# A fused patch-embedding, attention and routed-expert kernel: the attention stage reordered on TensorE and VectorE, and two of its fp32 products computed as three products of rounded parts

## The diff under test

Six things are done. On TensorE, probs times v of an image moves from the end of its step to the next step, behind the scores; all four masks move behind the sums; the v projection moves behind the transposes of the probabilities. On VectorE, the copy of the third group of transposed probabilities moves behind the logits copy and the aggregation of the second layer norm's statistics. From the third image on, the v projection and the output projection are each three products of parts in the rounded type (high x high, high x low, low x high). The high parts are made by added copies on ScalarE, the low parts by added subtractions on GpSimd, for the weights once, for the activations in each step. The parts of the weights and activations use buffers that only the experts' stage used.

```diff
 # GpSimd
+            def lower_w(n, whole, up, low):
+                pool.wait_ge(wT_upper, n + 1)
+                pool.tensor_tensor(low, whole, up.bitcast(F32), ALU.subtract).then_inc(wT_split, 1)
+            def lower_xnT(n, par):
+                pool.wait_ge(xnT_upper, n - WHOLE + 1)
+                pool.wait_ge(xnT_copied, n + 1)
+                pool.wait_ge(v_ps, n - 1)
+                pool.tensor_tensor(xnT_low[:, par], xnT[:, par], xnT_up[:, par].bitcast(F32), ALU.subtract)\
+                    .then_inc(xnT_split, 1)
+            def lower_oT(b):
+                pool.wait_ge(oT_upper, b - WHOLE + 1)
+                pool.wait_ge(proj_ps, b)
+                pool.tensor_tensor(oT_low, oT, oT_up.bitcast(F32), ALU.subtract).then_inc(oT_split, 1)
...
                 if ahead is not None:
                     pool.wait_ge(xnT_ps, s + 1)
                     normalise(ahead, par)
+                if early(s, 1):
+                    lower_w(0, w_attnT[:, :, 2 * E:3 * E], wv_up, wv_low)
+                    lower_w(1, w_projT, wp_up, wp_low)
+                if n is not None and not early(n, WHOLE):
+                    lower_xnT(n, 1 - par)
+                if b is not None and not early(b, WHOLE):
+                    lower_oT(b)
...
                 if isinstance(s, int) and s == B:
...
 # ScalarE
+                if not early(n, WHOLE):
+                    act.activation(xnT_up[:, par], source, ACT.Copy).then_inc(xnT_upper, 1)
...
+            def upper_oT(b):
+                act.wait_ge(o_done, b + 1)
+                act.wait_ge(proj_ps, b)
+                act.activation(oT_up, oT, ACT.Copy).then_inc(oT_upper, 1)
...
+                if b is not None and not early(b, WHOLE):
+                    upper_oT(b)
                 if f is not None:
                     exponentiate(0)
...
 # TensorE
+                terms = ((xnT_up, wv_up), (xnT_up, wv_low), (xnT_low, wv_up))
+                for i, (x_part, w_part) in enumerate(terms):
+                    for k in range(EC):
+                        ins = pe.matmul(V[0:T, 0:E], x_part[:, par, k, :], w_part[:, k, :],
+                                        start=(i == 0 and k == 0), stop=(i == 2 and k == EC - 1))
...
+            def project_out(b):
...
+                terms = ((oT_up, wp_up), (oT_up, wp_low), (oT_low, wp_up))
+                for i, (o_part, w_part) in enumerate(terms):
+                    if i == 2:
+                        pe.wait_ge(oT_split, b - WHOLE + 1)
+                    for k in range(EC):
+                        ins = pe.matmul(O[0:T, PROJ:PROJ + E], o_part[:, k, :], w_part[:, k, :],
+                                        start=(i == 0 and k == 0), stop=(i == 2 and k == EC - 1))
...
+                if b is not None:
+                    pe.wait_ge(v_copied, b + 1)
...
+                    for c in range(EC):
+                        for v in range(2):
+                            for j in range(PAIRS):
+                                out = O[32 * j:32 * j + 32, c * T:(c + 1) * T]
+                                ins = pe.matmul(out, v_pad[:, 1 - par, ...], probsT[:, j, c, v, :],
+                                                start=(c == 0 and v == 0), stop=(v == 1), skip_group_check=True)
+                    ins.then_inc(pv_ps, 1)
...
                 if n is not None:
                     project_qk(n, 1 - par)
+                if f is not None:
+                    probs_T(0)
                 if b is not None:
-                    pe.wait_ge(o_done, b + 1)
-                    for k in range(EC):
-                        ins = pe.matmul(O[0:T, PROJ:PROJ + E], oT[:, k, :], w_projT[:, k, :],
-                                        start=(k == 0), stop=(k == EC - 1))
-                    ins.then_inc(proj_ps, 1)
+                    project_out(b)
                 if r is not None:
                     find_logits(r)
+                if m is not None:
+                    pe.wait_ge(v_copied, f + 1)
+                    norm_T(m, par)
                 if f is not None:
-                    probs_T(0)
+                    probs_T(1)
+                    probs_T(2)
+                    probs_T(3)
                 if n is not None:
...
                     project_v(n, 1 - par)
-                if m is not None:
-                    norm_T(m, par)
                 if f is not None:
-                    probs_T(1)
-                    probs_T(2)
-                    probs_T(3)
-                    if n is not None:
-                        for g in range(NG - 1):
-                            next_mask(g)
-                    probs_copied(2)
-                    probs_copied(3)
+                    for g in range(NG):
+                        probs_copied(g)
...
                     ins.then_inc(sums_ps, 1)
-                    for c in range(EC):
...
-                    ins.then_inc(pv_ps, 1)
                     if n is not None:
-                        next_mask(NG - 1)
+                        for g in range(NG):
+                            mask(g)
 # VectorE
+                if r is not None and not choosing:
+                    keep_logits(r)
+                if b is not None:
+                    dve.bn_aggr(mv2[:, 1 - par, :], six2[:, 1 - par, :]).then_inc(ln2_stats, 1)
                 if f is not None and not routing:
                     dve.wait_ge(pT_ps, NG * f + 3)
...
                     dve.tensor_copy(probsT[:, 2, :, :, :], ...)
-                if r is not None and not choosing:
-                    keep_logits(r)
-                if b is not None:
-                    dve.bn_aggr(mv2[:, 1 - par, :], six2[:, 1 - par, :]).then_inc(ln2_stats, 1)
```

More of the change, by code:

```diff
@@ L164, in fusion_program, with halves @@
         w2_low = sb("w2_low", [128, FC, E], F32R)
+        wv_up, wp_up = w2_up[:, 0:EC, :], w2_up[:, EC:2 * EC, :]
+        wv_low, wp_low = w2_low[:, 0:EC, :], w2_low[:, EC:2 * EC, :]
+        def halves(room):
+            flat = room[:, :, :].rearrange("p c s -> p (c s)")
+            pairs = flat[:, 0:2 * EC * T].rearrange("p (s k t) -> p s k t", s=2, k=EC)
+            return pairs, flat[:, 2 * EC * T:3 * EC * T].rearrange("p (k t) -> p k t", k=EC)
+        xnT_up, oT_up = halves(act_up)
+        xnT_low, oT_low = halves(act_low)
+        WHOLE = 2
         attn_w = sb("attn_w", [128, EC * 3 * E + EC * E])
@@ L294, in fusion_program @@
         xnT_copied = sem("xnT_copied")
+        xnT_upper = sem("xnT_upper")
+        xnT_split = sem("xnT_split")
+        oT_upper = sem("oT_upper")
+        oT_split = sem("oT_split")
+        wT_upper = sem("wT_upper")
+        wT_split = sem("wT_split")
         qk_ps = sem("qk_ps")
@@ L584, in attention @@
             def attention(s, par):
-                ahead, b = entry(s + 2), entry(s - 1)
+                ahead, n, b = entry(s + 2), entry(s + 1), entry(s - 1)
                 if ahead is not None:
@@ L658, in _ @@
             act.activation(b1T[:, :], bank[6][:, 0:X * FC], ACT.Copy).then_inc(wT_copied, 1)
+            for up, whole in ((wv_up, w_attnT[:, :, 2 * E:3 * E]), (wp_up, w_projT)):
+                act.wait_ge(wT_copied, 4)
+                act.activation(up, whole, ACT.Copy).then_inc(wT_upper, 1)
             act.wait_ge(v_ones, 1)
@@ L667, in copy_xnT @@
                     act.wait_ge(v_ps, n - 1)
-                act.activation(xnT[:, par, :, :], V[:, E:E + EC * T].rearrange("p (k t) -> p k t", k=EC),
-                               ACT.Copy).then_inc(xnT_copied, 1)
+                source = V[:, E:E + EC * T].rearrange("p (k t) -> p k t", k=EC)
+                if not early(n, WHOLE):
+                    act.activation(xnT_up[:, par], source, ACT.Copy).then_inc(xnT_upper, 1)
+                act.activation(xnT[:, par, :, :], source, ACT.Copy).then_inc(xnT_copied, 1)
+            def upper_oT(b):
+                act.wait_ge(o_done, b + 1)
+                act.wait_ge(proj_ps, b)
+                act.activation(oT_up, oT, ACT.Copy).then_inc(oT_upper, 1)
             def copy_q(n):
@@ L717, in attention @@
             def attention(s, par):
-                f, n, m, r = entry(s), entry(s + 1), entry(s + 2), entry(s - 2)
+                f, n, m, b, r = entry(s), entry(s + 1), entry(s + 2), entry(s - 1), entry(s - 2)
                 def copy_pT(g, copied=pT_copied):
@@ L892, in project_v @@
             def project_v(n, par):
-                for k in range(EC):
-                    ins = pe.matmul(V[0:T, 0:E], xnT[:, par, k, :], w_attnT[:, k, 2 * E:3 * E],
-                                    start=(k == 0), stop=(k == EC - 1))
-                ins.then_inc(v_ps, 1)
+                if early(n, WHOLE):
+                    for k in range(EC):
+                        ins = pe.matmul(V[0:T, 0:E], xnT[:, par, k, :], w_attnT[:, k, 2 * E:3 * E],
+                                        start=(k == 0), stop=(k == EC - 1))
+                    ins.then_inc(v_ps, 1)
+                    return
+                pe.wait_ge(xnT_split, n - WHOLE + 1)
```

(51 more changed lines are left out.)

## The computation

```python
h = patch_embedding(x)                       # 16 images, 36 patches each, two layer norms
h = concatenate([cls + h, txt], axis=1)      # (16, 114, 256): 114 tokens an image, 256 wide
# attention, 16 heads of 16, causal
xn = layernorm(h)
q, k, v = split(xn @ w_attn.T, 3)
p = softmax(where(causal, q @ k.T * 16 ** -0.5, -inf))
h = h + (p @ v) @ w_proj.T
# routed feed-forward, 8 experts, d_ff 1024: each token goes to one
xn = layernorm(h)
probs = softmax(xn @ gate_w)
e, weight = argmax(probs), max(probs)
h = h + weight * (gelu(xn @ w1[e] + b1[e]) @ w2[e] + b2[e])
```

## The kernel as it stood

| what | value |
| --- | --- |
| median of 3 runs | 383.43 us |
| the profiled execution's own time | 382.35 us |
| its span, first to last instruction | 380.5 us |
| busy share of the span: TensorE, its weight loads, VectorE, ScalarE, GpSimd | 92%, 80%, 74%, 50%, 27% |
| mean granted TensorE clock | 0.978 |
| TensorE busy from 110 to 130 us / from 190 to 210 us | 20.00 us / 14.09 us |
| one step between two score products of the loop (118.67 to 128.44 us) | 9.77 us |
| a ScalarE copy of 128x228 (L704) | 0.36 us |
| a GpSimd subtraction of 114x256 (L551) | 0.61 us |

### Profiler output for the unedited kernel

How to read it: one execution, slowest core, us unless ns; L and a number is a source line. 1 busy time by engine, 2 the same in 40 slices (tenths; PEclk the granted TensorE clock), 3 DMA queues, 4 the chain that set the end, 5 groups by cost and what they waited for, 6 DMA issues and landing times.

```text
span 380.5 us, 9673 instructions
## 1 busy us (share of the span) xinstructions
PE 350.0 (92%) x3332; PEld 302.6 (80%) x3332; DVE 282.3 (74%) x570; ACT 192.0 (50%) x471; POOL 104.4 (27%) x176
## 2 busy tenths in 40 slices
PE   4979988898999999999994899999999999999992
PEld 2657666787888887888863699899999999999991
DVE  1865688988888888888899627438787787877860
ACT  1472255544555555555564145246575665656640
POOL 5542532122222222222000400423333424224221
PEclk9999999999999999999998599999999999999998
DMA  7572039940000000000002686954665657563100
GB/s 185 146 246 70 30 120 350 349 149 27 26 26 25 25 25 25 25 25 25 25 27 95 209 301 234 361 195 152 218 223 185 250 170 252 187 204 132 32 2 0
DMA packets 24998, 50.89 MB, mean 134 GB/s; under 512 B 2206, under 2 KB 15239, under 8 KB 24847
## 3 DMA queue, kind: packets, MB, share of 16 engines
q1 hardware_dynamic: 21351, 42.15, 33.4%
q0 software_dynamic: 2816, 7.64, 6.1%
q10 hardware_dynamic: 808, 0.79, 0.7%
HBM read 44.37 MB, written 7.21 MB: 136 GB/s over the span
## 4 chain that ended last, share of the span: by engine, by line
PE 71%; DVE 13%; DMA 5%; issue 3%; POOL 3%; ACT 3%; SPq 1%; DVEq 0%; POOLq 0%; ACTq 0%
PE bank L1069 18%; PE bank L1081 12%; PE bank L888 5%; PE bank L960 5%; DMA rows_room<-token_rows,from_row 4%; PE bank L980 4%; PE bank L900 4%; PE bank L1094 4%; PE bank L1031 4%; DVE w_ring L1450 3%; PE bank L1038 3%; DVE smax L1443 3%; ACT experts L641 3%; PE bank L894 2%; PE bank L996 2%
## 5 line engine op out<-in xcount | busy, mean ns | idle before, releaser
L1069 PE MATMUL bank<-blkT,w_ring 128*128 128x128 f32 x704 | 83.6, 278 | 0.0
L1069 PEld LDWEIGHTS bank<-blkT,w_ring 128*128 128x128 f32 x704 | 82.1, 194 | 0.2
L775 ACT ACTIVATE rows_room<-bank,b1T 128x128 f32<-128x128 f32 x176 | 49.8, 366 | 28.8 <-PE bank L1069 28.7
L730 ACT ACTIVATE w_ring<-w_ring 114x456 f32<-114x456 f32 x64 | 36.4, 582 | 33.5 <-DVE w_ring L1450 33.4
L765 ACT ACTIVATE w_up<-experts 128x1024 fp32r x34 | 34.1, 1050 | 35.5 <-PE bank L1081 32.4
L571 POOL DMA_INDIRECT rows_room<-token_rows,from_row x22 | 22.9, 1043 | 78.6 <-DVE blk_out L1595 72.5
L1443 DVE TENSOR_REDUCE smax<-bank 114x4 f32<-114x456 f32 x64 | 38.7, 625 | 3.5 <-PE bank L980 3.3
L513 POOL TENSOR_TENSOR rs<-mv,eps 114x1 f32<-114x1 f32 (+2 forms) x23 | 4.4, 190 | 132.4 <-DVE mv L1535 99.6
L1582 DVE TENSOR_TENSOR w_low<-experts,w_up 128x1024 fp32r<-128x1024 f32 x34 | 40.0, 1219 | 0.1
L1081 PE MATMUL bank<-w_up,act_up 128*128 128x256 f32 x136 | 39.9, 293 | 0.0
L1450 DVE TENSOR_TENSOR w_ring<-bank,smax 114x456 f32<-114x456 f32 x64 | 38.6, 623 | 0.0
(11 more groups left out here) (177 smaller groups left out, 644.7 us busy)
## 6 DMA issues: line engine op xcount, KB each, us to landing
w_ring<-in_L_ffn_w_dram SPq DMA_DIRECT2D x22, 1024.0 KB, 4.9
experts<-in_L_ffn_w_dram SPq DMA_DIRECT2D x8, 1024.0 KB, 12.3
token_rows<-work SPq DMA_DIRECT2D x16, 228.0 KB
experts<-in_x_dram SPq DMA_DIRECT2D x3, 576.0 KB, 7.2
rows_room<-in_txt_dram SPq DMA_DIRECT2D x1, 1232.0 KB
attn_w<-in_L_ffn_b_dram SPq DMA_DIRECT2D x1, 1024.0 KB, 8.9
experts<-in_L_tok_W_proj_dram ACTq DMA_DIRECT2D x2, 384.0 KB, 5.8
experts<-in_L_attn_w_attn_dram SPq DMA_DIRECT2D x1, 768.0 KB, 4.8
```

Of the source, the lines that this page charges most:

```text
L730: act.activation(probs[:, g, :, :], probs[:, g, :, :], ACT.Exp, scale=float(DK) ** -0.5)\
L775: ins = act.activation(actT[:, par, c, :], bank[2 * par + c // 4][:, c % 4 * 128:(c % 4 + 1) * 128], ACT.Gelu, bias=b1T[:, bass.ds(e * FC ...
L1069: ins = pe.matmul(bank[2 * par + n][:, j * 128:(j + 1) * 128], w1_now[:, slot, c, f * 128:(f + 1) * 128], blkT[:, par, c, :], start=(c == ...
```

## Expected

The prediction took most of the attention loop as bound by TensorE, with VectorE's loop close behind. It summed 383.4 - 3.9 (loop) + 2.5 (late gather) = 382.0 us, range 379.0 to 385.3 us.

## Measured

Slower: a run takes 0.76% more time than it did.

The kernel after took 385.64 us (median of 7 runs, 384.49 to 387.04) against 383.02 us for the kernel before beside it (382.07 to 383.68). The ratio is 1.0076, 95% interval 1.0053 to 1.0098: the change made the kernel slower. The two medians lie 2.6 us apart; the ratio puts it at about 2.9 us.

What follows compares the result with a forecast made beforehand.

Steps and rivals of the forecast that it cites:

- a hand-over 2.5 us longer: Step 16, gather of the experts' first block: late by 3.3 us, counted as 2.5 us with less traffic beside it.
- Most of the attention loop is bound by TensorE: Attention loop: TensorE sets the time of most of it, with VectorE's loop close behind; no size given.
- The two projections together save 0.28 us a step: Output and v projections: 0.86 us each becomes about 0.72 us as six rounded products, saving 0.28 us a step together.
- The masks no longer stand between the last transpose and the sums: Attention step: three masks took 0.77 us there when one waited for a copy; the v projection fills it with 0.72 us.
- VectorE's last copy: VectorE's order in the attention step: the copy comes 0.3 us later, counted against the savings.
- Over 15 steps about 3.9 us: Whole attention loop: each step 0.2 to 0.3 us shorter, about 3.9 us over 15 steps.
- The gather leaves 3.3 us late: Step 16, GpSimd: the last image's subtraction precedes the first block's gather, which leaves near 214.0 instead of 210.73 us.
- The strongest way to end slower: VectorE's later copy or GpSimd's work keeps the step's old length, gather costs full 3.3 us, clock low longer: about 386 us.
- Slower by over 0.3%: Whole kernel: outcome given 0.23, against 0.50 for faster by over 0.3% and 0.27 for within 0.3%.

## Looking back

### Why the prediction was wrong

The prediction was 382.0 us, with a range up to 385.3 us and faster as the likelier side. Measured were 385.64 us, 0.76% slower. The main cause: the work that feeds the rounded parts stands in front of the first gather, which left 3.3 us later and put the experts' stage 2.5 us back in the trace, and the loop that was to pay for it gained 1.3 us in all and nothing from the rounded products. With the gathers put in front again the ratio fell from 1.0076 to 1.0036, so 1.5 of about 2.9 us are shown to be the gather's; a gather 5.3 us late, and nothing else, made the kernel before 3.1 us slower; with the new order but fp32 projections there was no loss (ratio 0.9997, 0.9975 to 1.0020). Of the remaining 0.36% the trace shows where it lies (the first block's products at 1.2 GHz for longer, the fifth block's gather landing later), but not why.

The forecast was a loop 3.9 us shorter and a hand-over 2.5 us longer. In the two traces the loop is 1.26 us shorter and the hand-over 2.46 us longer, 0.59 us were lost ahead of the loop and 1.51 us behind the first block.

**"Most of the attention loop is bound by TensorE": this step failed.** The profile showed TensorE busy for 20.00 of 20 us and a chain of nothing but its products. That was read as a full engine, but a matmul that starts late is hidden there by the modelled end of the one before. In the kernel before, the load of a mask stood 0.39 us for VectorE's copy, and TensorE's row shows no gap there:

```profile
126.08 0.13 PEld L900 LDWEIGHTS bank<-mask_bf,ident_bf 114*114 114x114 bf16 x1 [0.39 <-DVE w_ring L1529]
```

With the new order the step was 9.75 us whether the output and v projections took 1.42 us (rounded) or 1.74 us (fp32). What sets it is a ring of waits through TensorE, VectorE and ScalarE. The timeline of the kernel after shows one turn of it:

```profile
118.14 1.04 PE L1059 MATMUL bank<-work 32*114 32x228 f32 x16
...
119.19 1.17 DVE L1522 TENSOR_REDUCE smax<-bank 114x4 f32<-114x456 f32 x2 [0.26 <-PE bank L1059]
...
122.74 1.16 DVE L1529 TENSOR_TENSOR w_ring<-bank,smax 114x456 f32<-114x456 f32 x2
...
123.40 1.12 ACT L782 ACTIVATE w_ring<-w_ring 114x456 f32<-114x456 f32 x2
...
123.74 1.44 PE L1043 MATMUL bank<-ident,w_ring 114*114 114x114 f32 x12
...
125.22 0.55 ACT L776 ACTIVATE w_ring<-bank 114x456 f32<-114x456 f32 x1 [0.25 <-PE bank L1043]
...
126.04 0.57 PEld L1117 LDWEIGHTS bank<-w_ring,ones_pair 114*32 114x32 f32 x16 [0.36 <-ACT w_ring L776]
...
126.98 0.98 PE L983 MATMUL bank<-mask_bf,ident_bf 114*114 114x456 bf16 x4
...
127.89 1.04 PE L1059 MATMUL bank<-work 32*114 32x228 f32 x16
```

Scores (L1059) start at 118.14 us; VectorE works without a gap from 119.19 to 123.90 us on the row maxima and subtractions; the last exponential (L782) ends at 124.52, the last transpose of the probabilities (L1043) at 125.18, ScalarE's last copy of them (L776) at 125.77; then the row sums (L1117), the masks (L983), and the next scores at 127.89 us, 9.75 us after the first. The v projection runs beside the copy, so making it shorter only lets TensorE wait: the chain of waits has 0.18 us of nothing in front of the sums. (The 0.36 us of idle weight loading there says less: 0.34 to 0.37 us stand in front of the masks and the scores too, where no copy is waited for.) With two of the four masks moved from behind the sums to in front of them, the products being the same, the step was 9.50 us, 0.25 us less.

The ring and TensorE's own work are nearly of one length, though. With fp32 projections no wait is left in TensorE's chain, and the step is 9.75 us all the same. So "bound by TensorE" was wrong for the kernel after, where TensorE had room; for the fp32 kernel the two limits lie too close together for these runs to part them.

**"The two projections together save 0.28 us a step": right as a duration, zero as time.** They took 1.42 us instead of 1.72 to 1.74 us, and the step did not follow.

**"The masks no longer stand between the last transpose and the sums", which was to give most of 0.2 to 0.3 us a step: half seen.** They went to the other side of the sums, and there they are on the ring. From sums to scores the way became 0.21 us shorter (128.44 less 126.41 us before, 127.89 less 126.07 us after), because four masks replace probs times v and one mask; from scores to sums it became 0.19 us longer (7.74 us before, 7.93 us after). VectorE's last copy, forecast 0.3 us later in its order, ended 0.13 us later behind the scores (7.48 us, before 7.35 us) and still ahead of ScalarE's. Only the first steps, with layer-norm statistics on VectorE, came up to the forecast: 0.58, 0.33 and 0.26 us. "Over 15 steps about 3.9 us" is the term that was mis-sized most: it measured 1.3 us.

**"The gather leaves 3.3 us late": right.** It left at 214.05 us, as forecast. Priced at 2.5 us it cost 2.46 us up to the first block's products. The exact hit is in part luck, since the 2.5 us was a rounded guess below 3.3 us. What was not priced is behind it: the fifth block's gather took 0.97 us longer from its issue to the transposes that wait for it. With the first gathers put in front this one was late by 0.8 us too, as with the new order alone, so most of it does not belong to the first gather.

**The strongest way to end slower,** a step at its old length while the late gather costs its full 3.3 us, was put at about 386 us. The time was hit, the causes only in part: the step did stay nearly at its old length, but not through VectorE's copy, which ended at 125.62 us, 0.15 us before ScalarE's, and the late gather cost 2.5 us. Slower by over 0.3% had a chance of 0.23, less than a step bound elsewhere would have asked for.

### What to carry to other kernels

An engine that is busy all the time in the profile may still be only passed through: before paying other engines to relieve it, follow one item of the loop through all engines and back to the same instruction, and see whether the work to be shortened lies on that ring or beside it. Making shorter what lies beside the ring only makes room. The room pays when work that lies on the ring is moved into it: two products made shorter took nothing off, and two masks moved into the room took 3.8 us off. Whether the masks alone would have done it was not run. Work that is added to an in-order engine has to be placed by its wait, not by its length: a subtraction of 0.7 us in front of a gather put the stage behind it back by 2.5 us, and made a step over 5 us longer once when it stood behind another wait.

### What the runs showed of the hardware

A product with 256 columns takes 0.12 us with both operands in the rounded type; in fp32 it is two instructions and 0.43 us (0.86 us for two products). So three rounded products in place of one fp32 product save 17% (0.71 against 0.86 us for two), not more.

Probs times v, 32 products that write 32 columns each, took 0.79 us in the kernel before, where it followed the sums, whose tiles have the same shape, and 0.93 us in the kernel after, between the scores, which read 32 rows, and full-size transposes. In front of it the weight loads stand still for 0.30 us in the kernel after:

```profile
119.10 0.75 PEld L1073 LDWEIGHTS bank<-w_ring,work 114*32 114x32 f32 x32 [0.30 <-issue]
```

The Trainium skill, TensorEngine Tiling (Array Packing), Key Properties, states that changing the tiling mode, not just the tile, drains TensorE; these rows agree with it, and put it here at about 0.14 us of the step.
